# Attention on one core: the value sums move from the even to the odd units, behind the placing of the next head's maxima

## The diff under test

The sums that stood in units 0 and 2 (the third and fourth step of the head before) move to units 1 and 3, and those of units 4 and 6 (first and second step) to units 5 and 7. In each of these odd units the sum comes directly behind the placing. In kind 0 the turning ("turn") and the output product ("out") of a finished group of heads follow behind the sum. No instruction is added or taken away; all engines follow the new order.

```diff
                 order.append(("b", t, u))
                 ahead(i + AHEAD)
-                if u in (0, 2) and t > 0:
-                    order.append(("o", t - 1, 2 + u // 2))
+
                 if u % 2 == 1 and t + 1 < 16:
                     order.append(("place", t + 1, u // 2))
+                if u in (1, 3) and t > 0:
+                    order.append(("o", t - 1, 2 + u // 2))
+                if u in (5, 7):
+                    order.append(("o", t, u // 2 - 2))
                 if kind == 0 and t >= 4 and t % 4 == 0 and u in (5, 7):
                     order.append(("turn" if u == 5 else "out", t // 4 - 1, 0))
-                if u in (4, 6):
-                    order.append(("o", t, u // 2 - 2))
                 if u == 6 and t + 1 < 16 and kind == 0:
                     order.append(("values", t + 1, 0))
             order += [("o", 15, 2), ("o", 15, 3)]
```

## What the kernel has to compute

```python
# L0 attention: q = k = v; 16 groups ("heads"), each a (batch, tokens, 8) block of q
q = einsum('bse,oe->bso', x, wq) + bq
qh = q.reshape(HEADS, b, s, hd); kh = qh; vh = qh
attn = softmax(einsum('hbqd,hbkd->hbqk', qh, kh) / sqrt(EMB), axis=-1)
out = einsum('hbqk,hbkd->hbqd', attn, vh).reshape(b, s, emb)
return einsum('bse,oe->bso', out, wu) + bu

# L3 attention, 16 heads of width 8, keys in blocks of 128
for k_blk, v_blk in blocks:
    s_blk = einsum('bhqd,bhkd->bhqk', q, k_blk) * scale
    m = max(s_blk, axis=-1, keepdims=True)        # of this block
    e = exp(s_blk - m)
    num = num + einsum('bhqk,bhkd->bhqd', e, v_blk)
    den = den + sum(e, axis=-1, keepdims=True)
out = num / den
return out @ w_o
```

## The kernel as it stood

| what | value |
|---|---|
| time, median of 3 runs | 1907.3 us (1906.95 to 1912.02) |
| time of the profiled execution | 1908.38 us |
| span of the profiled execution | 1906.5 us |
| busy over the span: TensorE (PE), VectorE (DVE), ScalarE (ACT), GpSimd (POOL) | 82%, 66%, 54%, 32% |
| kind 0 main loop, 350 to 375 us: PE, DVE, ACT busy | 24.64, 20.96, 20.82 of 25 us |
| kind 3 main loop, 1650 to 1680 us: PE, DVE, ACT busy | 29.43, 26.39, 24.89 of 30 us |
| granted TensorE clock in both stretches | 1.00 |
| value sums, first to last start | 253.4 to 475.7 us (kind 0) and 1530.5 to 1733.4 us (kind 3) |

### Profiler output for the unedited kernel

The page is one execution under the profiler, slowest core; times in us unless marked ns, Lnnn a source line. Parts: engine busy times, 40 slices in busy tenths (PEclk is TensorE's granted clock), DMA queues, the critical chain, the costliest instruction groups (busy, mean ns, idle before and its releaser), DMA issues.

```text
span 1906.5 us, 25621 instructions
## 1 busy us (share of the span) xinstructions
PE 1569.1 (82%) x9076; PEld 1063.6 (56%) x9076; DVE 1260.9 (66%) x2947; ACT 1029.7 (54%) x1832; POOL 603.5 (32%) x593
## 2 busy tenths in 40 slices
PE   4998499999699699839999966996893699997693
PEld 3776133332477578617878964885892222223693
DVE  5687488894588734474425956594783688883783
ACT  2653177787454355345537732763571378884472
POOL 3674200000387401144016737672305100002303
PEclk9999589999799799869999977996896699998897
DMA  4120714400121200110000010000661723300572
GB/s 149 54 60 12 144 24 51 50 1 1 60 83 38 67 1 1 40 58 10 1 1 11 1 44 1 2 1 14 186 205 36 163 44 51 50 1 1 158 216 82
DMA packets 113702, 103.64 MB, mean 54 GB/s; under 512 B 17654, under 2 KB 98630, under 8 KB 113352
## 3 DMA queue, kind: packets, MB, share of 16 engines
q1 hardware_dynamic: 110734, 97.02, 20.8%
q0 software_dynamic: 2048, 4.20, 0.7%
q10 hardware_dynamic: 792, 0.79, 0.2%
HBM read 88.21 MB, written 13.76 MB: 53 GB/s over the span
## 4 chain that ended last, share of the span: by engine, by line
PE 49%; DVE 27%; POOL 9%; ACT 5%; issue 5%; DMA 3%; POOLq 1%; SPq 0%; DVEq 0%; ACTq 0%
PE bank L93 9%; PE bank L94 8%; PE bank L95 8%; PE bank L2325 5%; PE bank L2340 5%; DVE x L1494 5%; PE bank L2295 4%; DVE mx L2510 4%; DVE xn L240 2%; PE bank L2302 2%; DVE st L201 2%; DVE q L709 2%; POOL yg L1991 1%; PE bank L955 1%; POOL hid L796 1%
## 5 line engine op out<-in xcount | busy, mean ns | idle before, releaser
L2510 DVE TENSOR_REDUCE mx<-bank 128x1 f32<-128x512 f32 (+1 forms) x512 | 323.6, 680 | 74.6 <-PE bank L2295 71.9
L2440 ACT ACTIVATE e<-bank 128x512 f32<-128x512 f32 x512 | 276.7, 596 | 62.2 <-PE bank L2325 59.1
L2325 PE MATMUL bank<-qq,kk 99*128 99x512 bf16 (+1 forms) x512 | 160.9, 394 | 2.3 <-ACT e L2440 1.8
L2577 POOL TENSOR_TENSOR osb<-ot,rc 128x128 f32<-128x128 f32 x32 | 12.9, 404 | 449.7 <-DVE rc L2535 449.7
L1510 POOL TENSOR_TENSOR midl<-mid,midh 128x512 fp32r<-128x512 f32 (+1 forms) x96 | 131.8, 1382 | 72.6 <-ACT midh L1430 72.4
L1035 DVE TENSOR_TENSOR hl<-q,hh 128x512 fp32r<-128x512 f32 x64 | 48.7, 760 | 127.4 <-ACT hh L1005 105.5
L184 PE MATMUL bank<-cf,xn 128*128 128x128 f32 x192 | 42.2, 361 | 100.2 <-DVE xn L240 75.9
L93 PE MATMUL bank<-wdh,midh 128*128 128x256 f32 (+1 forms) x384 | 113.4, 295 | 10.2 <-DVE x L1494 9.7
L218 POOL TENSOR_SCALAR rs<-mv 128x4 f32<-128x4 f32 x48 | 11.8, 245 | 343.6 <-DVE mv L205 342.8
L94 PE MATMUL bank<-wdl,midh 128*128 128x256 f32 (+1 forms) x384 | 110.8, 289 | 0.0
L95 PE MATMUL bank<-wdh,midl 128*128 128x256 f32 (+1 forms) x384 | 110.5, 288 | 0.0
(11 more groups left out here) (399 smaller groups left out, 4623.7 us busy)
## 6 DMA issues: line engine op xcount, KB each, us to landing
w<-in_L_ffn_W SPq DMA_DIRECT2D x30, 512.0 KB
w<-in_L_ffn_W SPq DMA_DIRECT2D x30, 256.0 KB
qq<-scratch SPq DMA_DIRECT2D x19, 384.0 KB
w<-in_L_ffn_w_kernel SPq DMA_DIRECT2D x16, 344.0 KB
w<-in_L_ffn_w_kernel SPq DMA_DIRECT2D x16, 320.0 KB
wo<-in_L_ffn_wo_kernel SPq DMA_DIRECT2D x16, 320.0 KB
w<-in_L_ffn_W SPq DMA_DIRECT2D x30, 128.0 KB
sorted_y<-y SPq DMA_DIRECT2D x30, 128.0 KB, 1.8
```

Of the source, the lines that this page charges most:

```text
L2325: e.matmul(b_bank(t, u, j), keys(kk[0:K], t, b)[:, k * 128:(k + 1) * 128], queries(qq[0:K], t, b), start=True, stop=True).then_inc(*at_b.t ...
L2440: e.activation(er[u][:, j * 512:(j + 1) * 512], b_bank(t, u, j), ACT.Exp, bias=0.0, scale=scale).then_inc(*at_e.tick(n, t, u, j))
L2510: e.tensor_reduce(mxa[t % 3][:, o:o + nkb], bank[place_a["a", t, u, j]].rearrange("p (k n) -> p k n", k=nkb), X, ALU.max).then_inc(*at_max ...
```

## A guess before measuring

The prediction took TensorE to bound both attention loops. It summed -11.5 to -24, +32, 0 to +6 and -3 us to +17 in the likeliest case: 1924 us, range 1910 to 1937, with a 0.74 chance of slower.

## On the chip

Change in run time: +0.81%.

The changed kernel takes 1922.4 us (median of 9 runs, 1920.0 to 1929.9) against 1907.2 us (10 runs) of the kernel before: the ratio is 1.0081, with a 95% interval of 1.0068 to 1.0095. By the ratio it is slower by about 15.4 us. Its profiled execution has a span of 1922.0 us. All lines behind the change are one higher in the new file (L2302 is now L2303, L2340 is L2341).

The account below looks back on a forecast made before the run.

Parts of the forecast that it names:

- The wait for the split: Each head's first placing, both attention loops: TensorE's wait for VectorE's split maxima grows about 1.07 us, 30 heads, +32 us.
- A pair of units: Both attention loops: with the sum behind the placing, 128 pairs lose 0.09 us each, perhaps another 0.1: -11.5 to -24 us.
- Two "a" steps close together and the later transpose: Attention heads: bunched "a" steps and the later transpose out of bank 6 may add 0.2 us a head, 0 to +6 us.
- Three output products in kind 0 wait less: Kind 0: three output products, each waiting 1.1 us for ScalarE's copy, now have a sum between: -3 us.
- The way to the other side: Both pauses go and maxima come sooner: 24 us saved, half of the 32 lost, about 1896 us; chance of faster 0.1.

## Review

### Why the change made the kernel slower, and where the prediction held

In both attention loops (kind 0 and kind 3) the score matmuls "a" give the row maxima, VectorE splits a head's maxima, TensorE places them, and the score matmuls "b" of the next head use them. The main cause: the first placing of a head needs the split of the head's maxima, and that chain, from the start of the last score matmul "a" to the placing, takes 2.83 us before and after the change. Before, a value sum of 0.98 us lay in that stretch; the change put it behind the placing, TensorE works through its list in order, and its wait grew from 0.28 to 1.27 us in a kind 3 head, from 8.7 to 34.7 us over both attention loops. With the maxima computed one unit sooner and the changed order otherwise as it is, no placing waited, and the kernel took 0.9912 of the time of the kernel before (1893.1 against 1909.8 us) where the changed one took 1.0081: 32 us less. With only the first of the four sums put back in unit 0, it took 1908.0 us, as the kernel before (1909.8 us on that chip).

The prediction said 1924 us, 1910 to 1937; 1922.4 us was measured. Point by point:

- *The wait for the split grows by about 1.07 us a head, +32 us.* The mechanism is right. The size is high: 26.0 us more wait was measured. The prediction counted 30 heads, the traces have 14 waits in each loop, 28. In kind 3 a head gave 1.27 - 0.28 = 0.99 us; the "a" in front of the placing starts 0.92 us after the one that completes the maxima (1600.50, 1601.42), not 0.88 as two steps of 0.44 would have it, and such small delays come off the wait. In kind 0 it was 0.89 us a head (12.4 us over 14). What is left, 26.0 - 15.4 = 10.6 us, is what the change gave back elsewhere, less some 2 us that the clock took (below). The two kernels without the wait say much the same: 1893.1 us with the changed order against 1903.4 with the old one.
- *A pair of units (eight units make a head) loses 0.09 us for sure and perhaps 0.1 more, -11.5 to -24 us.* On TensorE both came: 0.21 us a pair, 0.09 in front of the sum and 0.12 between placing and sum (1.18 us from the placing's start to the next matmul, 1.30 for the two apart). But little of it arrived: of the 0.21 a plain pair in kind 3, from "b" to "b", keeps 0.13 us (3.11 against 3.24), and the pair in which VectorE also transposes the finished sum nothing (3.28). The head of kind 3 adds up: +0.85 in the pair with the split's wait (4.44 against 3.59 us), -0.13 in each of two plain pairs, +0.04 in the one with the transpose, so +0.63 us; the trace has heads of 13.94 against 13.30 us.
- *Two "a" steps close together and the later transpose, 0.2 us a head, 0 to +6 us.* This term was too small in kind 3: of the 4 x 0.21 = 0.84 us a head saved on TensorE 0.36 arrive (0.14 + 0.13 + 0.13 - 0.04), so about 0.5 is lost. The trace shows where: in a plain pair the placing comes 0.62 us after the second "a" (1605.81 to 1606.43) instead of 0.53, in the pair with the transpose 0.73 (1608.98 to 1609.71), each behind a weight load that waited for VectorE's reductions. These waits grew from 2.5 to 22.6 us in kind 3. They only ate up the saving and did not make the slowdown: they stayed (25.3 us) in the kernel that took 1893.1 us.
- *Three output products in kind 0 wait less, -3 us.* Measured: 3.2 to 1.1 us, so -2.1 us.
- *The way to the other side, 1896 us, because the maxima come sooner by themselves,* did not happen: the chain kept its 2.83 us to the hundredth. With the maxima really sooner, by one unit, the time fell to 1893 us.

That 1924 came within 2 us of 1922.4 is in part luck. The likeliest sum was +32 for the wait and -15 for all the rest; measured were +26.0 and -10.6. The wait was 6 us too high and the return 4 us too high, and the two errors nearly cancelled.

Not forecast: the granted TensorE clock, once it had risen, fell again in each loop of the changed kernel's profile. In kind 3 it fell just behind a wait for the split, and that head took 15.55 us where its neighbours took 13.95, 1.6 us more. Windows of 1 us: start and end, then busy time (and instructions) of TensorE, its weight loads, VectorE, ScalarE and GpSimd; the last number but two is the granted clock:

```profile
1586.00:1587.00 1.00, 0.50 (x3) 0.10 (x1) 0.93 (x4) 1.00 (x3) 0.00 (x0) 1.00 0.99 164
1587.00:1588.00 1.00, 0.23 (x7) 0.26 (x11) 0.93 (x4) 0.06 (x1) 0.00 (x0) 0.95 0.95 156
1588.00:1589.00 1.00, 1.00 (x11) 0.21 (x2) 0.83 (x2) 0.58 (x1) 0.00 (x0) 0.50 1.43 115
```

Matmuls filled 0.50 and 0.23 of the two microseconds before the clock stood at 0.50, its lower level of 1.2 GHz. Kind 0 has a like stretch, from about 383 to 386 us; its head took 15.68 us against 15.37 for the same head before, which had no fall, so it cost far less. Some 2 of the 15 us passed this way in the profiled execution. Whether the long waits cause the falls is open: the same wait at 1602 us was followed by none, and the two kernels whose waits for the split were short (first sum back in unit 0; sum ahead of the placing) show a fall in the same head of kind 0, each behind a wait of 1.61 us for VectorE's reductions.

Also open: the rest of what the changed order is worth without the wait. In kind 3 it is 0.09 us a head (12.86 against 12.95 us), as the pairs with the transpose and the split keep nothing. In kind 0 the profiles of the two kernels with the sooner maxima differ by 9.4 us, of which 2.7 lie in a head that ran longer at the lower clock, and 3.3 in the three heads with an output product; the other 3.4 us were not isolated.

### What to carry to other kernels

On an engine that takes its work in order, before moving a filler, measure the chain from the step that starts it to the step that needs it (here 2.83 us) and add up what the engine has left to do in between (here 1.4 us); the difference is the wait. If an order is better in itself but opens such a wait, start the chain earlier in the same edit: here the changed order lost 0.8% with the maxima 15 units ahead and gained 0.9% with 16, where the old order with 16 gained 0.4%. What a reordering saves on one engine arrives only where the others keep up: 0.21 us a pair were saved on TensorE, some 0.13 arrived in a plain pair of kind 3, and nothing in the pair with the transpose.

### What the runs showed of the hardware

A placing and a sum that follow each other run in part at the same time on TensorE. The placing writes partitions 96 and up, the sum's first three matmuls write the partitions from 0, 32 and 64, and the trace starts them 0.02 us apart (1609.71 and 1609.73). The Trainium skill, "TensorEngine Tiling (Array Packing)", section "Key Properties", says that tiles in different parts of the array work independently and load weights and multiply in parallel; the two starts agree with that. The two together cost 1.18 us, against 0.32 + 0.98 = 1.30 us when each is followed by a full-width matmul. The order does not matter: with the sum ahead they cost 1.20 us.

From the full-width "a" to the narrow sum 0.53 us passed (1603.92 to 1604.45) and to the narrow placing as well (1602.63 to 1603.16), instead of the 0.44 between full-width steps; the changed order has one such gap of 0.09 us less in each pair. The same section says that "Changing tiling mode (not just tile) drains the TensorE"; the longer gaps fit that, though no run here changed the width alone.

With three PSUM banks for "a", VectorE's reductions did not quite take up the uneven rhythm. With "a" steps 0.9 and 2.2 us apart in turn instead of 1.3 and 1.9, the second step's weight load waited 0.36 to 0.53 us for the reductions. VectorE itself waited longer for "a" than before (36.8 us against 19.3 in kind 3), but that came with the wait for the split: from 1550 to 1690 us it waited 24.0 us in the changed kernel, 12.9 in the kernel before and 13.8 in the changed order with the maxima sooner.
